# Attention values brought to one position per partition through a DRAM scratch instead of by two transpositions

## The diff under test

The values are no longer transposed. Once the gathered value rows are patched, two DMAs store them to a DRAM scratch `window_v` (2 MB), and 24 DMAs load them as pieces of one position's 128 features (512 bytes) into `v2`; six more load the tails from `scratch_v` into `v2t`. They are issued on SyncE's queue in three steps. The probabilities' tails are transposed for each head (48 rows, heads side by side). The masks become differences, written by ScalarE ahead of the turns; the gains are prepared by ScalarE. Half of the weight selection moves ahead of the patches on GpSimd. The key and value projection of the first rows runs ahead of the second transposition of x's copies, the weights are loaded earlier, and TensorE runs 18 matmuls on zeros first.

```diff
+            sp.dma_start(xn[:, halves[0], :], x_rows[:, halves[0], :]).then_inc(got_x[0], 16)
             for r in range(2, BT):
                 sp.dma_start(tab[T * r:T * r + T, :], table).then_inc(got_tab, 16)
...
+            sp.dma_start(wT[:, :, :], w_qkvT.rearrange("(c p) n -> p c n", p=P)).then_inc(got_w, 16)
             sp.dma_start(ints[:, 1, :], subjects.partition_broadcast(P)).then_inc(got_ints, 16)
...
+            for tile in range(2):
+                sp.wait_ge(patched_v[tile], 16)
+                sp.dma_start(window_v[P * tile:P * tile + P, :], vg[:, tile, :]).then_inc(window_stored[tile], 16)
+            for tile in range(2):
+                sp.wait_ge(patched_k[tile], 16)
+            for tile in range(2):
+                sp.wait_ge(window_stored[tile], 16)
+            for k, (lo_, hi_) in enumerate(((0, 8), (8, 16), (16, 32))):
+                if k < 2:
+                    b = slice(16 * k, 16 * k + 16)
+                    for j in range(NWR):
+                        sp.dma_start(v2t[BLOCK * j:BLOCK * j + BLOCK, b, :],
+                                     scratch_v[B * j:B * j + B, :].rearrange("b (o d) -> o b d", o=BLOCK)[:, b]).then_inc(got_tails, 16)
+                for j in range(BACK):
+                    sp.dma_start(v2[BLOCK * j:BLOCK * j + BLOCK, lo_:hi_, :],
+                                 window_v[B * j:B * j + B, :].rearrange("b (o d) -> o b d", o=BLOCK)[:, lo_:hi_]).then_inc(got_v2[k], 16)
...
-        turns = [("v", 2, q) for q in range(4)] + [("k", 2, q) for q in range(4)]
-        turns += [("tail", 0, q) for q in range(8)]
-        turns += [("v", tile, q) for tile in range(2) for q in range(4)]
-        turns += [("q", q % 2, q // 2) for q in range(4)]
-        mains = [("main", 0, q) for q in range(8)]
         keys = [("k", tile, q) for tile in range(2) for q in range(4)]
-        turns += keys[:4] + mains[:4] + keys[4:7] + [("norm", 0, 0)] + keys[7:]
+        turns = [("k", 2, q) for q in range(4)] + [("q", q % 2, q // 2) for q in range(4)]
+        turns += [("norm", 0, 0)] + keys
...
-            return copy(dst.rearrange("p b (j o) -> p o j b", o=BLOCK)[:, 4 * q:4 * q + 4], src)
+            return copy(dst.rearrange("p b (j o) -> p b j o", o=BLOCK)[:, :, :, 4 * q:4 * q + 4], src.rearrange("p o j b -> p b j o"))
...
             # GpSimd
+            pool.wait_ge(subj_ready, 1)
+            pool.wait_ge(got_l1, 16 * 2 * BT)
+            pick_weights(range(4))
             for tile in range(2):
                 patch_gathered(tile, vg, scratch_v, (stored_v, 16), got_vg, patched_v)
             for tile in range(2):
                 patch_gathered(tile, kg, scratch_k, (stored_k, 32), got_kg, patched_k)
-            nc.gpsimd.memset(prob[:, :, :, NPOS:SECOND], 0.0).then_inc(zeroed, 1)
-            pick_weights()
+            pick_weights(range(4, NSUB))
...
             # VectorE
-            def main_mask(n):
-                for start in (0, NPOS):
-                    ins = v.tensor_scalar(mask[:, n, start:start + P], cst("rpos")[:, 0:P], lower[:, n:n + 1], None, ALU.is_lt)
-                ins.then_inc(main_mask_ready, 1)
-            main_mask(0)
-            main_mask(1)
...
-                    v.tensor_tensor_reduce(masked[:, n % 3, g, :], PB[:, g, 0:NPOS], mask[:, n, P * (g % 2):P * (g % 2) + NPOS],
+                    v.tensor_tensor_reduce(masked[:, n % 3, g, :], PB[:, g, 0:NPOS], mask[:, n, :],
...
-                if n + 2 < NPAIR:
-                    main_mask(n + 2)
                 if n == 0:
-                    take_turned(range(early, len(turns)))
                     pick_biases()
...
             # ScalarE
+            def attention_mask(n):
+                a.activation(mask[:, n, 0:P], cst("rpos")[:, 0:P], ACT.Relu, scale=-1.0, bias=lower[:, n:n + 1])
+                a.activation(mask[:, n, P:NPOS], cst("rpos")[:, P:NPOS], ACT.Relu, bias=upper[:, n:n + 1]).then_inc(mask_ready, 1)
+            for n in range(NPAIR):
+                attention_mask(n)
...
-                a.copy(pT[:, n % 2, 512:768], PB[:, 5, 0:256]).then_inc(p_tail_ready, 1)
+                a.copy(pTt[:, n % 2, :], PB[0:TAIL, 5, :]).then_inc(p_tail_ready, 1)
...
             # TensorE
+            keep_warm(18, 7)
...
+            pe.wait_ge(got_w, 16)
+            project_kv(0)
+            project_kv(1)
             pe.wait_ge(got_const, 16)
             pe.wait_ge(vid_ready, 1)
...
-                    for at, keys in ([(0, slice(0, NPOS))], [(0, slice(P, NPOS)), (TAIL, slice(0, P))])[g % 2]:
-                        for i in range(2):
-                            ins = t.matmul(PB[64 * i:64 * i + 64, g, at:at + keys.stop - keys.start], qT[rows, 2 * n + i].rearrange("p h t -> p (h t)"),
-                                           kT[rows, 2 * n + i, keys], start=True, stop=True, tile_position=(HD * g, 64 * i))
+                    for i in range(2):
+                        ins = t.matmul(PB[64 * i:64 * i + 64, g, 0:NPOS], qT[rows, 2 * n + i].rearrange("p h t -> p (h t)"),
+                                       kT[rows, 2 * n + i, :], start=True, stop=True, tile_position=(HD * g, 64 * i))
...
-                    ins = t.transpose(PB[:, 5, P * j:P * j + P], prob[:, n % 3, j, P:2 * P], ident)
-                    if j:
-                        ins.then_inc(p_tail_done, 1)
                     for g in (2 * j, 2 * j + 1):
-                        ins = t.transpose(PB[:, 4, P * g:P * g + P], prob[:, n % 3, j, (SECOND + TAIL) * (g % 2):(SECOND + TAIL) * (g % 2) + P], ident)
+                        ins = t.transpose(PB[0:TAIL, 5, P * g:P * g + P], prob[:, n % 3, g, P:NPOS], ident)
+                        if g == 3:
+                            ins.then_inc(p_tail_done, 1)
+                        ins = t.transpose(PB[:, 4, P * g:P * g + P], prob[:, n % 3, g, 0:P], ident)
...
+                if n in (0, 4, 8):
+                    pe.wait_ge(got_v2[n // 4], 16 * BACK)
+                if n in (0, 8):
+                    pe.wait_ge(got_tails, 16 * NWR * (1 + n // 8))
+                for part, values, probs in ((0, v2, main), (1, v2t, tail)):
+                    for i in range(2):
+                        col = P * (n % 2) + 64 * i
+                        for g in range(G):
+                            q = slice(HD * g, HD * g + HD)
+                            ins = t.matmul(PB[q, 6, col:col + 64], values[:, 2 * n + i, q], probs[:, g, i],
+                                           start=(part == 0 and i == 0), stop=(part == 1), tile_position=(0, HD * g), skip_group_check=True)
...
-            for n in range(NPAIR + 4):
-                if n == 0:
-                    for u in range(early, len(turns)):
-                        turn(u)
```

More of the change, by code:

```diff
@@ L45 @@
 TAIL = NPOS - P
-SECOND = NPOS + 16
-WRAP = NPOS + P
 NPAIR = B // 2
@@ L225, in build @@
         patched_k = [sem(f"patched_k{i}") for i in range(2)]
+        window_stored = [sem(f"window_stored{i}") for i in range(2)]
         patched_v = [sem(f"patched_v{i}") for i in range(2)]
+        got_tails = sem("got_tails")
+        got_v2 = [sem(f"got_v2_{i}") for i in range(3)]
+        heat_ready = sem("heat_ready")
         stored_out = sem("stored_out")
         dve_done, pool_done = sem("dve_done"), sem("pool_done")
-        zeroed, wrapped = sem("zeroed"), sem("wrapped")
         perm_ready, ids_ready, vid_ready = sem("perm_ready"), sem("ids_ready"), sem("vid_ready")
@@ L251, in build, with comp_bank @@
         block = ctx.enter_context(nc.Block())
-        turns = [("v", 2, q) for q in range(4)] + [("k", 2, q) for q in range(4)]
-        turns += [("tail", 0, q) for q in range(8)]
-        turns += [("v", tile, q) for tile in range(2) for q in range(4)]
-        turns += [("q", q % 2, q // 2) for q in range(4)]
-        mains = [("main", 0, q) for q in range(8)]
         keys = [("k", tile, q) for tile in range(2) for q in range(4)]
-        turns += keys[:4] + mains[:4] + keys[4:7] + [("norm", 0, 0)] + keys[7:]
+        turns = [("k", 2, q) for q in range(4)] + [("q", q % 2, q // 2) for q in range(4)]
+        turns += [("norm", 0, 0)] + keys
         norms = turns.index(("norm", 0, 0))
[L261 to L265, removed]
+        banks = [2, 4, 5, 3, 6, 7, 0, 1]
+        bank_of = [banks[(u + 4) % 8] for u in range(len(turns))]
+        dve_kinds = {"q": (0, 1, 2, 3), "k": (0, 2), "norm": (0,)}
+        by_dve = [u >= 4 and (2 * i + tile if kind == "q" else i) in dve_kinds.get(kind, ()) for u, (kind, tile, i) in enumerate(turns)]
+        def comp_bank(half, o):
+            return (6, 7, 0, 1)[2 * half + o]
         def took(u):
@@ L280, in copy_turned @@
                 return copy(rqS[:, :, :].rearrange("p n g -> p (n g)"), bank[:, 0:NPAIR * G])
[L281 to L289, removed]
             if kind == "q":
@@ L293, in copy_turned @@
             src = bank[:, 0:4 * nj * B].rearrange("p (o j b) -> p o j b", o=4, j=nj)
```

(137 more changed lines are left out.)

54 lines of the change are left out of this document (27 added, 27 removed).

## The computation

```python
q, k, v = x @ Wq.T, x @ Wk.T, x @ Wv.T          # per head
q, k = rope(rms(q, q_scale), pos), rope(rms(k, k_scale), pos)   # pos = kv_lens + t
k_blocks = k_blocks.at[blk, :, off, :].set(k)   # blk = block_tables[pos // 16], off = pos % 16
v_blocks = v_blocks.at[blk, :, off, :].set(v)
k_all, v_all = k_blocks[block_tables], v_blocks[block_tables]
allowed = (kpos <= pos) & (kpos > pos - 128)
p = softmax(where(allowed, q @ k_all.T * 256 ** -0.5, -inf))
x = x + (p @ v_all) @ Wo.T
x = x + (einsum("bct,bcd->bdt", x, w[subjects]) + bias[subjects][:, :, None])
```

## Baseline

| | us |
|---|---|
| median of 3 runs | 126.52 (125.0 to 126.66) |
| the profiled execution | 125.1 |
| its span | 123.2 |

### Its profile

The page is one execution under the profiler, slowest core; times in us unless marked ns, Lnnn a source line. Parts: engine busy times, 40 slices in busy tenths (PEclk is TensorE's granted clock), DMA queues, the critical chain, the costliest instruction groups (busy, mean ns, idle before and its releaser), DMA issues.

```text
span 123.2 us, 3444 instructions
## 1 busy us (share of the span) xinstructions
PE 99.1 (80%) x1270; PEld 78.9 (64%) x1270; DVE 102.3 (83%) x349; ACT 73.3 (60%) x221; POOL 71.4 (58%) x107
## 2 busy tenths in 40 slices
PE   0039899999562999999269578999999999998861
PEld 0039889888452999998158356657676767675540
DVE  0399823999999999999968999999999999978421
ACT  1307619735625699939448667676767676767110
POOL 8337789899960882788800777644444444444400
PEclk9999999999999559999986999999999999999999
DMA  2986999999548542000000000000020002001111
GB/s 72 295 259 221 205 216 194 311 412 410 215 112 261 165 120 80 3 0 0 0 5 0 0 8 0 5 0 0 5 85 8 3 5 85 5 0 48 43 43 43
DMA packets 5744, 12.14 MB, mean 99 GB/s; under 512 B 1710, under 2 KB 4142, under 8 KB 4846
## 3 DMA queue, kind: packets, MB, share of 16 engines
q0 software_dynamic: 1376, 6.44, 17.3%
q1 hardware_dynamic: 3968, 4.95, 13.4%
q10 hardware_dynamic: 384, 0.53, 1.3%
HBM read 12.82 MB, written 2.62 MB: 125 GB/s over the span
## 4 chain that ended last, share of the span: by engine, by line
DVE 42%; PE 33%; issue 7%; POOL 6%; DMA 5%; ACT 4%; SPq 1%; ACTq 0%
PE PB L983 6%; POOL xboth L433 6%; DMA xn<-in_x 5%; PE PB L814 4%; DVE kg L653 4%; DVE mask L638 4%; DVE kg L552 3%; DVE vg L552 3%; PE PB L938 3%; PE PB L948 3%; PE PB L952 3%; DVE qsw L560 3%; PE PB L808 3%; PE PB L923 3%; DVE xboth L666 2%
## 5 line engine op out<-in xcount | busy, mean ns | idle before, releaser
L433 POOL TENSOR_TENSOR xboth<-xboth,rden 128x352 f32<-128x352 f32 x32 | 24.1, 773 | 27.4 <-DVE rden L659 27.4
L770 ACT ACTIVATE xboth<-kg,low 128x176 f32<-128x176 f32 x64 | 27.5, 431 | 14.2 <-DVE low L653 14.2
L653 DVE CUSTOM_DVE_ANT_0 kg<-PB,mask,rqS 128x176 f32<-128x176 f32 x64 | 21.4, 389 | 1.3 <-issue 1.2
L666 DVE COPY xboth<-PB 128x512 f32<-128x512 f32 x16 | 11.0, 688 | 3.2 <-PE PB L952 3.2
L638 DVE TENSOR_SCALAR mask<-C,lower 128x128 f32<-128x128 f32 x32 | 12.4, 430 | 0.0
L948 PE MATMUL PB<-C,xboth 128*128 128x128 f32 x32 | 10.0, 313 | 2.5 <-POOL xboth L433 1.7
L770 ACT ACTIVATION_READ_ACCUMULATOR xboth<-kg,low 128x1 f32 x64 | 12.0, 187 | 0.0
L952 PE MATMUL PB<-C,xboth 128*128 128x128 f32 x64 | 11.8, 273 | 0.0
L297 ACT COPY kT<-PB 128x384 f32<-128x384 f32 (+1 forms) x8 | 7.0, 956 | 6.3 <-PE PB L896 6.3
L938 PE MATMUL PB<-kT,qT 32*64 32x176 f32 (+2 forms) x384 | 9.7, 281 | 1.2 <-ACT kT L297 1.2
L808 PE MATMUL PB<-qsw,xn 128*128 128x128 f32 x16 | 3.6, 423 | 8.1 <-DMA xn<-in_x 8.1
(11 more groups left out here) (179 smaller groups left out, 249.6 us busy)
## 6 DMA issues: line engine op xcount, KB each, us to landing
xn<-in_x SPq DMA_DIRECT2D x2, 512.0 KB, 6.3
scratch_v<-vg SPq DMA_DIRECT2D x1, 768.0 KB, 4.3
scratch_k<-kg SPq DMA_DIRECT2D x2, 384.0 KB, 3.0
out<-xn SPq DMA_DIRECT2D x3, 256.0 KB, 2.2
wT<-in_w_qkvT SPq DMA_DIRECT2D x1, 512.0 KB, 9.0
C<-in_shape_const ACTq DMA_DIRECT2D x1, 440.0 KB, 5.3
woT<-in_w_oT SPq DMA_DIRECT2D x1, 256.0 KB, 9.8
out<-xn SPq DMA_DIRECT2D x2, 128.0 KB, 1.7
```

The lines of the kernel that those rows point to most:

```text
L433: nc.gpsimd.tensor_tensor(pr, pr, rden[:, n, 2 * j:2 * j + 2].unsqueeze(2).broadcast_to([P, 2, NPOS]), ALU.mult).then_inc(normed, 1)
L653: v.tensor_tensor_reduce(masked[:, n % 3, g, :], PB[:, g, 0:NPOS], mask[:, n, P * (g % 2):P * (g % 2) + NPOS], rqS[:, n, g:g + 1], 3e38, A ...
L666: v.tensor_copy(pT[:, n % 2, 0:512], PB[:, 4, :]).then_inc(p_main_ready, 1)
L770: a.activation(prob[:, n % 3, g // 2, SECOND * (g % 2):SECOND * (g % 2) + NPOS], masked[:, n % 3, g, :], ACT.Exp, scale=-1.0, bias=low[:, ...
```

## Timing with the edit

Run time went up by 1.9%.

| | before | after |
|---|---|---|
| median, us | 126.42 | 127.68 |
| lowest and highest of 5 | 125.0 to 126.66 | 127.22 to 130.47 |
| the profiled execution | 125.1 | 128.96 |
| its span | 123.2 | 127.2 |

The change makes the kernel slower: ratio 1.019, 95% interval 1.013 to 1.025. A ratio leaves disturbed executions out, a median does not.

What follows compares the result with a forecast made beforehand. VectorE was taken to bound the stretch before the pair loop, then a cycle through GpSimd's products and TensorE's transpositions. 126.5 - 7 - 0.5 + 2 + 1 = 122, less some half microsecond for cheaper scores: 121.5 us, range 118 to 125.

Steps and rivals of the forecast that it cites:

- the price of the new DMA path: Values stored, then loaded as 512-byte pieces: pair 0 waits 0 to 2 us for them, 1 on average.
- later pieces have slack: In the pair loop, pieces after those pair 0 needs arrive in time, so no further wait was counted.
- not all comes back, I count 7 us ahead of the loop: Ahead of the pair loop, steps of 8.25 us go; query copies, norms and eight key transpositions remain sequential, so 7 us gained.
- The four steps: Chain ahead of the loop: masks 1.19 us, window copies 2.39, second transposition's copies 1.11, four late transpositions 3.56; all go.
- Nothing from the masks in the loop: Pair loop, about 3.07 us a pair: removing VectorE's two masks a pair was expected to gain nothing.
- Beside that cycle: VectorE's masks lie outside the pair's cycle of GpSimd product, transpositions, main copy, reciprocal, product again; about 3.07 us a pair.
- Eight transpositions for six give back about 2 us: Pair loop: tails turned per head add two transpositions a pair; sixteen pairs times 0.12 to 0.18 lose about 2 us.
- The first pieces arrive at 62 to 63 us, a wait of 0 to 2: First 1,792 pieces take 7.4 us and are there at 62 to 63 us; pair 0 wants them at about 64.
- The way to the other side: First pieces, issued singly on one queue, come 7 us late; loop stands at pair 0, 127.5 us; chance of slower 0.08.
- Projecting earlier gives 0.5: Ahead of the pair loop, projecting earlier may give 0.5 us more.

## Review

### Why the prediction was wrong

**The main cause: a queue full of small pieces delayed TensorE's instructions, which the prediction did not weigh at all.** The step that failed is the price of the new DMA path: a wait of 0 to 2 us at pair 0, 1 on average, and nothing later ("later pieces have slack"). The path cost 5.5 us by medians, in pair 2 and behind it. The changed kernel puts 5,632 pieces of 512 bytes (4,096 of the windows, 1,536 of the tails) on the DMA engines between 55 and 79 us. TensorE, in the middle of pair 2's products, stood still for 3.64 us with no semaphore to wait for, and ran mostly at half clock (0.58 from 80 to 86 us) behind that, which cost another 3.0 (together 6.6 in the traces, 5.5 by medians). With the path taken out, both were gone and the kernel took 122.2 us instead of 127.68. With the full traffic but products that wait for none of it, the stop stood at the same instruction. With four transpositions fewer ahead of it, it moved by exactly those 8 instructions. With the last step of loads held back, same bytes, the kernel took 124.82 us. The packet of a 16 KB block on a queue called "instruction" is recorded at 67.7 us without the traffic and at 74.0 with it, and TensorE went on 3.9 us after that.

The Trainium skill, page "Runtime: NRT & Kernel Launch", section "Instruction fetch mechanics", says that each sequencer fetches its instructions in blocks of 16 KiB over a DMA queue of its own, and that the cost of crossing a block is mostly hidden. The trace agrees on the size (10 packets, 0.16 MB) and in the kernel before on the hiding (from 56 us on none of TensorE's matmuls waits at "issue"); here it was not hidden, 3.64 us. The Trainium skill's page "DMA: Bandwidth & Descriptors", section "Queues, rings and completion order", has each engine turn between its queues packet by packet. By that rule alone a fetch should pass a long queue of pieces after a short wait; the trace shows one 6.3 us later than without the pieces, while the last step's loads themselves took 11.0 us from issue to landing. Whether the fetch queued behind the pieces or was served in turns and slowly, no run here settles.

**The step "not all comes back, I count 7 us ahead of the loop" was about twice what came.** The scores of pair 0 came 2.8 us earlier and the first main copy (of the transposed probabilities, out of PSUM) 3.7. The four steps, 4.69 us on VectorE and 3.56 on TensorE, did vanish from the chain. But so did the value transpositions that had kept TensorE busy: from 44 to 56 us it was busy 5.8 of 12 us instead of 12, its granted clock was 0.50 (1.2 GHz) instead of 0.79 and 1.00, and the last key transpositions took 5.60 us. Without the path, but with TensorE filled up by matmuls on zeros for about as long as it waited, they took 3.71 us and the first main copy came at 63.8 us, 6.2 ahead of the kernel before and 2.4 ahead of the same kernel without these matmuls. So the 7 us were nearly there, and TensorE's idle time and the low clock took 2.4 of them.

**"Nothing from the masks in the loop" was right in the amount.** VectorE went from 102.3 to 86.6 us of work, and two pairs still take 6.32 us at full clock, against 6.14 before (main copies on the chain at 91.75 and 97.89 us). With two of the eight transpositions of a pair left out, so six as before, two pairs take 6.07: there, masks and cheaper scores together are worth 0.04 us a pair. "Beside that cycle" does not hold for the first pairs, though. There the chain of the kernel before runs through the masks, 4.1 us in four steps, of which two are

```profile
72.07 1.03 DVE mask L638 x2
...
75.10 1.04 DVE mask L638 x2
```

Without them these pairs are no faster, as TensorE then sets a like pace: without the path 15 pairs take 47.2 us against 46.2.

**"Eight transpositions for six give back about 2 us" was right in kind and a little high.** Its 0.18 us each came from the row of the main transpositions; at full clock one takes 0.11 on the chain. At full clock leaving two out again brought two pairs from 6.32 to 6.07 us, 0.12 a pair or 1.9 for sixteen. The net loss in the loop without the path was 1.0 us, so something gave a part back, which was not tried by itself (fewer score matmuls, or the freed VectorE).

**"The first pieces arrive at 62 to 63 us, a wait of 0 to 2" was about right and looked at the wrong wait.** The last load of the first step was issued by 59.2 us, and such loads landed 5.0 us after their issue, so the values were there near 64 us. The products of pair 0 ran from 67.06 us with no wait for values. I had priced the packets (67 ns each) and asked only when their data would be there, not what else uses those engines.

**The way to the other side was named with the right time, 127.5 us, and the wrong mechanism; that the time fits is luck.** It was not the loop standing at pair 0 for late values: the kernel whose products wait for no piece is no faster (128.48 to 132.45 us).

**"Projecting earlier gives 0.5" fits the trace:** VectorE began the sums of the queries' squares at 46.85 us instead of 47.40. It was not tried by itself.

### What to carry to other kernels

Instructions of this long unrolled program arrive by DMA while it runs. Before filling all DMA engines with small pieces for 20 us, ask which engine crosses into a new block of instructions then; in a trace the sign is an idle time marked "issue" in the middle of a group without waits, and what helped here was to hold back a part of the pieces (one wait took the median from 127.68 to 124.82 us, with a shorter stop left at a later block).

Work that is taken off TensorE in a stretch where it waits for others is not pure gain: here the granted clock of that stretch fell to 0.50, and 32 transpositions behind it took 5.60 us, against 3.71 at full clock.

### What the runs showed of the hardware

- A stop by missing instructions is tied to a count: with 8 instructions fewer ahead of it, it stood 8 instructions later in the program and was as long, 3.61 against 3.64 us. With 432 more instructions ahead of the loop there was no stop at all, under the same traffic: the late packet then came about 10 us before TensorE needed its block (an estimate from the count).
- The DMA engines carried 512-byte pieces at 108 to 129 GB/s in stretches of 3 us at a busy share of 1.2, while the rows of 8 KB of the gathers moved at up to 418 GB/s in one slice of the page.
- A 16 KB packet of instructions took 0.9 us with the DMA engines free (67.7 us without the path) and 1.8 to 1.9 us among the pieces. TensorE went on 3.3 to 3.9 us after the packet's record in all four stops.
- One fp32 matmul of 128 columns counts as two in the records and took 0.23 us at full clock with its weight loads; a transposition counts as one and took 0.11.
